# Graph layers with gathered remainder groups: unpaced gathers, and sums taken and added later

**Profiler page.** How to read it: one execution, slowest core, us unless ns; L and a number is a source line. 1 busy time by engine, 2 the same in 40 slices (tenths; PEclk the granted TensorE clock), 3 DMA queues, 4 the chain that set the end, 5 groups by cost and what they waited for, 6 DMA issues and landing times. The chain is left out here.

```text
span 7385.6 us, 155046 instructions
## 1 busy us (share of the span) xinstructions
PE 6458.5 (87%) x46552; PEld 5741.6 (78%) x46552; DVE 4591.5 (62%) x17460; ACT 2208.5 (30%) x4851; POOL 5700.9 (77%) x4643
## 2 busy tenths in 40 slices
PE   5899998898898898998998998898979888699996
PEld 4777887787787787787887877777668888688885
DVE  5777777777777777753333333333677777577776
ACT  2222222222222222222222222222544444544444
POOL 5888888888888888888888888887457777477776
PEclk7777767767767767767667667766889999699996
DMA  5333322322223222322222222222333333333332
GB/s 136 35 34 34 34 34 34 35 34 34 33 34 35 34 34 34 34 31 27 27 27 27 27 28 27 27 27 25 120 88 85 83 85 75 85 84 85 86 84 78
DMA packets 715765, 372.48 MB, mean 50 GB/s; under 512 B 549520, under 2 KB 667045, under 8 KB 715155
## 3 DMA queue, kind: packets, MB, share of 16 engines
q0 software_dynamic: 317344, 155.81, 19.4%
q1 hardware_dynamic: 395649, 210.89, 11.1%
q10 hardware_dynamic: 2482, 2.00, 0.1%
HBM read 287.24 MB, written 81.09 MB: 50 GB/s over the span
## 5 line engine op out<-in xcount | busy, mean ns | idle before, releaser
L668 POOL DMA_INDIRECT future<-sbuf,sidx x1564 | 2500.7, 1599 | 484.6 <-issue 458.6
L654 POOL DMA_INDIRECT gbuf<-in_x_dram,gidx x1564 | 1606.9, 1027 | 483.2 <-issue 470.3
L1576 PE MATMUL bank<-rows,at_dst 128*128 128x192 bf16 x12544 | 1347.2, 249 | 0.5 <-ACT rows L1550 0.5
L1576 PEld LDWEIGHTS bank<-rows,at_dst 128*128 128x128 bf16 x12544 | 1072.3, 99 | 14.9 <-ACT rows L1550 1.2
L1550 ACT CAST rows<-bank 128x384 bf16<-128x384 f32 x1568 | 751.1, 479 | 976.4 <-PE bank L1564 974.0
L1468 DVE TENSOR_SCALAR at_dst<-iota,metaf 128x512 bf16<-128x512 f16 x3136 | 965.7, 365 | 10.3 <-PE bank L1576 8.9
L980 PEld LDWEIGHTS bank<-w1pe,featT 96*128 96x128 f32 x3128 | 729.6, 271 | 309.7 <-issue 309.2
L1432 POOL DMA_INDIRECT gb<-x,nidx x604 | 676.6, 1120 | 227.7 <-DVE at_dst L1468 114.9
L1432 POOL DMA_INDIRECT gb<-h,nidx x604 | 676.5, 1120 | 225.4 <-DVE at_dst L1468 113.3
L980 PE MATMUL bank<-w1pe,featT 96*128 96x128 f32 x3128 | 822.6, 357 | 0.0
L981 PE MATMUL bank<-w1px,srcT 65*128 65x128 f32 x3128 | 822.5, 357 | 0.0
(11 more groups left out here) (257 smaller groups left out, 10703.2 us busy)
## 6 DMA issues: line engine op xcount, KB each, us to landing
laneb<-lanes SPq DMA_DIRECT2D x448, 224.0 KB
gbuf<-in_x_dram,gidx POOLq DMA_INDIRECT x1564
comb<-in_edge_attr_dram SPq DMA_DIRECT2D x391, 64.0 KB
future<-sbuf,sidx POOLq DMA_INDIRECT x1564, 3.1
blkb<-blkrow SPq DMA_DIRECT2D x240, 98.0 KB
future<-zero POOLq DMA_DIRECT2D x16, 800.0 KB, 17.9
fut<-future SPq DMA_DIRECT2D x100, 125.0 KB
gb<-x,nidx POOLq DMA_INDIRECT x608, 2.4
```

What stands on the lines that cost most here:

```text
L654: pool.indirect_dma_start(out=gbuf[:, b, q, :], out_offset=None, in_=x[:, :], in_offset=bass.IndirectOffsetOnAxis(ap=gidx[:, b, q:q + 1], ...
L668: pool.indirect_dma_start(out=future[q][:, :], out_offset=bass.IndirectOffsetOnAxis(ap=sidx[:, b, q:q + 1], axis=0), in_=sbuf[:, b, q, :], ...
L1576: last = pe.matmul(psN(i, c), at_dst[:, t % DR, c * P:(c + 1) * P], rows16[:, j % AR, t % 2, :], start=(b == 0 and c % 2 == 0), stop=(b == ...
```

**Starting point.**

| | us |
|---|---|
| median of 3 runs (lowest to highest) | 7399.61 (7389.91 to 7416.35) |
| the profiled execution's own time | 7387.49 |
| its span in the trace | 7385.6 |
| first gather of the first layer begins | 5403.7 |
| last gather of the first layer begins | 6263.7 |

**Reference program.**

```python
def _sage_layer(x, src, dst, deg_inv, Wl, bl, Wr):
    agg = jax.ops.segment_sum(x[src], dst, num_segments=n) * deg_inv
    h = agg @ Wl.T + bl + x @ Wr.T
    norm = jnp.maximum(jnp.linalg.norm(h, axis=-1, keepdims=True), EPS)
    return jax.nn.relu(h / norm)

h = _sage_layer(x, src, dst, deg_inv, Wl0, bl0, Wr0)
h = _sage_layer(h, src, dst, deg_inv, Wl1, bl1, Wr1)
x = _layernorm(x + h)
```

**Modification.** The wait of each gather on the destination one-hots goes (with `AHEAD`). What stays for a gather is the copy of its indices and, from the eleventh group on, the sum that frees its place in the ring. A sum of a gathered group is taken ten steps later, the last ones at the latest at step 1565, and its add comes nine steps behind the sum instead of four.

```diff
-AHEAD = 4
...
-        take = [n * STEPS // REST + 10 for n in range(REST)]
-        added = [at + 4 for at in take]
+        take = [min(n * STEPS // REST + 20, STEPS - 3) for n in range(REST)]
+        added = [at + 9 for at in take]
...
                         if n >= POOLG:
                             pool.wait_ge(t_S, n - POOLG + 1)
                         for q in range(TILES):
-                            pool.wait_ge(t_at, max((TILES * n + q) * STEPS // (TILES * REST) - AHEAD, 0) + 1)
                             pool.sem_inc(t_open, 1)
                             pool.indirect_dma_start(
```

**Estimate beforehand.** The prediction took GpSimd's saturated gathers to bound both layers. An 86 us head start plus some 10 us for thinner one-hot bursts, less new TensorE waits, made 95: 7400 - 95 gives 7305 us, range 7240 to 7390.

**Outcome.** The edit saved 0.97% of the run time.

| | before | after |
|---|---|---|
| median (lowest to highest), us | 7394.76 (7374.71 to 7416.35) | 7321.83 (7317.2 to 7329.01) |
| span in the trace, us | 7385.6 | 7327.2 |

The change makes the kernel about 1% faster: the ratio is 0.9903, 95% interval 0.9879 to 0.9928, which is a gain of 53 to 89 us of 7394.76. A ratio here is taken over the single runs and is not the quotient of the medians; the kernel before has one run more here than in its median of three. The difference of the medians is 73 us, that of the two traces 58 us.

The account below looks back on a forecast made before the run.

Parts of the forecast that it names:

- GpSimd sets the pace of both layers: Two dense-and-gather layers: GpSimd runs saturated at 1.42 us a gather, and TensorE's last sum comes 3.4 us after the last gather begins.
- The pacing costs time only ahead of the first gather: GpSimd's gathers in a layer: one 43.3 us wait for the first destination one-hot; the pacing holds nothing back afterwards.
- GpSimd starts and ends about 43 us earlier in a layer, 86 us in two: Start of each dense-and-gather layer: unpaced gathers need only their index copy, so GpSimd gains about 43 us, 86 in two layers.
- The ring of ten groups lets 40 gathers run ahead: Layer start: 40 gathers, some 57 us, run while node rows are still split; later sums give room and free the ring.
- VectorE's freedom from waiting for sums is worth about 10 us: Dense-and-gather layers: VectorE loses its 123 us of waiting, thinning one-hot bursts with gathers up to 4.2 us; some 10 us allowed.
- TensorE gets new waits: Sums of gathered groups: TensorE's only sum bank is freed just one block before it is wanted; unsized deduction from some 10 us.
- TensorE's waits for gathered rows fall from 82 to about 40 us: TensorE ahead of its sums in a layer: waiting for gathered rows falls from 82 to about 40 us.
- The risk that VectorE crowds GpSimd: Gathers: VectorE without pauses raises their mean from 1.12 to 1.27 us, 91 us a layer, giving 7495 us; slower, chance 0.15.

**Why the prediction was right in its direction and cause, and high in its size.**

The measured gain is 73 us by the medians (53 to 89 by the interval) and 61.8 us where it arises in the traces, in GpSimd's time on the gathers of both layers, busy plus idle. The forecast was 95, inside its range but above that interval. The main cause is that the first gather of each layer no longer waits for the first destination one-hot: GpSimd, which sets the pace, begins 30.9 and 30.5 us earlier.

- *GpSimd sets the pace of both layers.* Right. Its gathers follow each other with 0.30 us between them in the kernel before and after, and the last sum of the first layer begins 3.4 us after the last gather before, 3.3 us after.
- *The pacing costs time only ahead of the first gather.* Right, and this is the main cause of the gain. With one wait put back in each layer, that of the first gather on the first destination one-hot, the changed kernel took 7390.96 us, the time of before (ratio 0.9995, 0.9983 to 1.0008). With the pacing alone removed, and sums and adds where they were, it took 7332.60 us, a ratio of 0.9921 (0.9900 to 0.9943) to the kernel before beside the whole change's 0.9903 (0.9879 to 0.9928). Dropping the 603 other waits of a layer shows no gain: the gaps before the gathers stay at 0.30 us; a single gap, of 0.93 us in the first layer before, had been longer.
- *GpSimd starts and ends about 43 us earlier in a layer, 86 us in two.* This is the term that was mis-sized. The 43.3 us were the whole idle time ahead of the first gather, and the first gather still needs its index copy, VectorE's first instruction behind the stage change. It waits 12.4 us for it in the first layer and 11.1 in the second, where it had waited 43.3 and 41.6 us. The head start is 30.9 + 30.5 = 61.4 us, not 86. The trace of the kernel before already showed what would stay: there too the first index copy ended 11.5 us behind GpSimd's last instruction ahead of the first layer.
- *The ring of ten groups lets 40 gathers run ahead, and the later sums give room for that and free the ring soon enough.* Forty gathers did run ahead, and no gather waited more than 0.3 us for a place in the ring. But the later sums weren't needed for it: with sums and adds where they were, the first gather of the first layer waited the same 12.4 us and none waited longer for a place. What the prediction left out is the second set of indices, whose copy stands behind the add of the fourth group: GpSimd waited 8.8 and 6.3 us for it behind the fortieth gather. With sums and adds where they were, this wait was 2.0 us in the first layer and gone in the second. Copying that set at the layer's start brought waits of 4.9 and 2.4 us at the third set instead and left the time at 7338.21 us, no better than the changed kernel's.
- *VectorE's freedom from waiting for sums is worth about 10 us, as it thins the bursts of one-hots that make single gathers long.* Not shown. The later sums and adds alone took 7398.84 us (ratio 0.9996, 0.9979 to 1.0013), with the wait for sums down from 123.4 to 9.3 us in the first layer; that interval holds both nothing and 10 us. With unpaced gathers, the two traces with early and with later sums differ by 13.6 us less in the gathers of both layers for the later ones and 12.9 us more in idle time, so that GpSimd's time is 0.7 us shorter; whether the shorter gathers come from the later sums stays open. In the changed kernel VectorE pauses in another place (ahead of the source one-hots 111.3 us in the first layer where it was 60.2) and still catches up in bursts: gathers of more than 1.5 us were 120 before and 127 after in both layers, those of more than 2.5 us 41 and 27.
- *TensorE gets new waits, since its one bank for sums is freed just before the next sum.* No wait of a sum for an add shows in either layer after. New are waits of 4.2 and 7.3 us for the one-hots of gathered groups.
- *TensorE's waits for gathered rows fall from 82 to about 40 us.* They fell to 50.1 us in the first layer, which is near 82.2 less the head start of 30.9. That they fall by the head start is not shown: in the second layer they fell from 77.3 to 55.1 us, by 22.2 where the head start was 30.5.
- *The risk that VectorE crowds GpSimd.* It did not come on the mean: a gather took 1.12 us before, 1.10 and 1.11 us after.

In sum, by the traces, for both layers: 61.4 us of head start, less 15.1 us of new waits for indices (8.8 and 6.3), plus 14.3 us by which the 1208 gathers were shorter (676.6 to 665.7 and 676.5 to 673.1), give 60.6 of the 61.8 us. Part of the 14.3 us belongs to the head start: the first 40 gathers of a layer, which now run beside the splitting of the node rows, took 40.4 and 41.4 us where they had taken 43.5 and 44.5. The rest, some 8 us, lies within what gathers vary between traces: 665.7 to 680.0 us a layer over all kernels here. The 11 us between 62 and the medians' 73 are not explained by the layers; the interval holds both, and GpSimd's DMAs of the first block alone, which no edit touches, took 4093.3 to 4115.4 us over the same kernels.

**What to carry to other kernels.**

When an engine runs saturated from its first instruction of a stage to its last, only its start and its rate count: look for what the first instruction waits for, and ask of a pacing wait whether it ever holds back anything but that one. Take as head start the difference to the next condition that the instruction still has, here an index copy behind a stage change, and not the whole idle time in the row; the trace of the kernel before shows when that condition is met. A run-ahead is also bounded by every small copy that feeds it: here the index sets held GpSimd before the ring of ten groups did.

**What the runs showed of the hardware.**

Gathers of the same size (128 rows) take 0.95 us as a rule and up to 5.57 us in the first layer of the changed kernel. GpSimd's and VectorE's timeline around the longest one:

```profile
5545.67 1.21 DVE L1466 TENSOR_SCALAR at_dst<-iota,metaf 128x512 bf16<-128x512 f16 x4
...
5546.29 0.95 POOL L1430 DMA_INDIRECT gb<-x,nidx  x1 [0.30 <-issue]
...
5547.31 1.01 DVE L1503 TENSOR_TENSOR whole<-whole,bank 128x128 f32<-128x128 f32 x4
5547.54 0.95 POOL L1430 DMA_INDIRECT gb<-x,nidx  x1 [0.30 <-issue]
...
5548.79 5.57 POOL L1430 DMA_INDIRECT gb<-x,nidx  x1 [0.30 <-issue]
...
5551.04 0.87 DVE L1466 TENSOR_SCALAR at_dst<-iota,metaf 128x512 bf16<-128x512 f16 x3
...
5552.85 1.40 DVE L1466 TENSOR_SCALAR at_dst<-iota,metaf 128x512 bf16<-128x512 f16 x5
5554.35 0.68 DVE L1486 TENSOR_TENSOR acc<-acc,bank 64x512 f32 x1
5554.67 0.95 POOL L1430 DMA_INDIRECT gb<-x,nidx  x1 [0.30 <-issue]
```

VectorE, late after joining the pieces of a dense window, ran without a pause from 5548.8 to 5554.3 us, 16 one-hots of destinations and two of sources in the main, and the gather that had begun with them ended with them, at 5554.36 us. The gather beside float32 additions of a PSUM operand took its 0.95 us. So did the one that began at 5546.29 us in the middle of four destination one-hots, so that such an overlap alone does not make a gather long. The Trainium skill's GPSIMD Engine Reference, section 8 (Key points), says that GpSimd shares its SBUF interfaces with VectorE and contends with those VectorE instructions that run in a two-port mode or have two SBUF inputs. The long gather and the one beside the float32 additions agree with it if the 16-bit one-hots are of that kind, which no run here shows by itself; the one that began at 5546.29 us shows no such contention. What this sharing costs the kernel as a whole was not measured.
